# Attention in a graph network: GpSimd's first gathers move one stage ahead, its additions behind the last gather

## The chip, the cores and the metric

One Trainium2 chip, one core. The metric is the device time of the whole program in microseconds, median of several runs. The program has five engines that work side by side, each through its own list of instructions: TensorE (PE; its weight loads are shown as PEld), VectorE (DVE), ScalarE (ACT), GpSimd (POOL) and SyncE (SP). They wait for each other through semaphores.

## The reference, cut to what matters

A graph of 3125 nodes and 103125 edges, sorted by target, passes through four layers. The change lies in the third, graph attention with two heads (`n` nodes, `src` and `tgt` the ends of an edge):

```
h = _layernorm(x, ln1_g, ln1_b)
q, k, v = h @ Wq + bq, h @ Wk + bk, h @ Wv + bv        # each [n, 2, 64]
e = (edge_attr @ We).reshape(-1, HEADS, C)
alpha = jnp.sum(q[tgt] * (k[src] + e), axis=-1) / math.sqrt(C)
amax = jax.ops.segment_max(alpha, tgt, num_segments=n)
ex = jnp.exp(alpha - amax[tgt])
den = jax.ops.segment_sum(ex, tgt, num_segments=n)
a = ex / (den[tgt] + 1e-08)
agg = jax.ops.segment_sum(a[:, :, None] * (v[src] + e), tgt, num_segments=n)
out = agg.reshape(n, HC) @ Wp + bp + x
...                                                     # layer norm, two dense layers with gelu, second residual
```

## The kernel before

The program is a row of stages. A stage is one block; it ends when every engine has drained, and GpSimd's part of that ending releases the others. Around the change stand `stage_layer1`, `stage_attend_tables`, `stage_attend`, `stage_nodes`.

**`stage_attend_tables`** stores the normed rows `hn` to the table `x_t` in DRAM (SP, L1382, semaphore `x_out`), folds the key, value and edge weights, computes the queries of all nodes on TensorE in groups, and stores them to `q_t`. ScalarE loads the source indices and VectorE makes the shifted keys for a later stage. GpSimd sets `pair_w` and the unused rows of `q_all` to zero (ScalarE's first copy waits for that), makes an iota, takes the largest absolute value over the partitions (`partition_all_reduce` of `gm` into `gall`), and adds two bias rows to `h` and `xs` (three additions on [128, 1600], L1415 to L1419) that only `stage_nodes` reads.

**`stage_attend`** takes the edges in 403 tiles of 256 (`T1`), and the target nodes in 49 blocks of 64 (`J2`). A visit is a tile with a block that it touches; there are 451 (`V2`). A tile needs the table row of each edge's source. Two ways lead to it:

- *Fetched* tiles (339, `FETCHED`): GpSimd issues two indirect DMAs of 128 rows each (L1594) from `x_t` into a ring `rows` of 64 tiles (`RT`).
- *Picked* tiles (two in every twelve from tile 22 on): TensorE picks the rows out of an fp16 table in SBUF by one-hot matmuls (L1645), with masks that VectorE makes. That table is scaled by the maximum `gall`; VectorE's `split()`, run once in the loop's step 3, makes it.

TensorE runs one loop over steps `i` from -2. In step `i` it turns tile `i + 2` (transposes of a fetched tile, L1620), turns the weights of visit `i - 3` (L1625), scores visit `i` (masks L1634, product L1637), does its part of the picks, and sums visit `i - 5` (L1655, which raises `summed`). VectorE takes maxima and rescales (L1741 to L1761), ScalarE takes exponentials and copies.

Before a gather, GpSimd waits for two things:

```
if n >= R:
    po.wait_ge(turned, step_of_tile(FETCHED[n - R]))
wait(po, summed, t - RT + J2)
```

The first keeps it at most 8 fetched tiles ahead of TensorE (R = 8, the semaphores `landed_g[n % R]` count landings). The second keeps a slot of the ring until the visits that may use its old tile are summed: for tile `t`, visit `t - 16` and all before it.

TensorE starts once VectorE has set the ring's column of ones, some constants and the accumulator (semaphore `init`).

Of the kernel before, what the change touches and what calls it, by code (L numbers as in the profile page):

```python
# [17 lines left out]
P = 128  # L18
NODES = 3125
EDGES = 103125  # L20
D = 64
# [1030 lines left out]
def stage_layer1(nc, m, halves, wts, biases, g1, b1, keep, at_in, we, wq, wk, wv, wp, bq, bk, bv):  # L1052


    with ExitStack() as ctx:
# [125 lines left out]
        @block.gpsimd  # L1181
        def _(po):
            for l in range(3):
                po.wait_ge(m.max_in, 3 + l)
                po.partition_all_reduce(gall, gm, P, bass.bass_isa.ReduceOp.max).then_inc(m.max_out, 1)
# [129 lines left out]
SUM_BEHIND = 5  # L1315
PICK_AHEAD = 4
STREAM_LOADS = 16 * (J1 // 4 + 3)
LATE_LOADS = (16 * (J1 // 4 + 4), 16 * (J1 // 4 + 1))
# [31 lines left out]

def gathers_before(n):

    return -(-(len(FETCHED) - n % R) // R) * 16


def stage_attend_tables(nc, m, keep, s_in, x_out, q_out, w_in, w1, w2, w3, bp, bb2, b3, g2, b2, b1, x_t, q_t, src, keys_t):

    with ExitStack() as ctx:
        sem = lambda n: ctx.enter_context(nc.semaphore(n))
        take = Take(m.big)  # L1360
        take.at = keep["end"]
        late = keep["end"] + JPAD + P + RT * 2 * XW + RT * TE - JN * P
        q_all = m.big[:, late:late + JN * P].rearrange("p (j n) -> p j n", j=JN)
# [3 lines left out]
        w_out = keep["w_out"]  # L1367
        hn, xs, h = m.node(2), m.node(0), m.node(3)
        pair_w, rows, cols = keep["pair_w"], keep["rows"], keep["cols"]
# [6 lines left out]
        nodes_in = lambda g: len(chunks(g)) * P  # L1376
        gm, gall, downI = m.colsN[:, 7, 0:1], m.colsN[:, 7, 1:2], m.colsN[:, 7, 8:9].bitcast(I32)
        block = ctx.enter_context(nc.Block())
# [24 lines left out]
        @block.gpsimd  # L1403
        def _(po):
            po.memset(pair_w, 0.0).then_inc(s_zero, 1)
            po.wait_ge(s_zero, 1)
            po.memset(q_all[D + DE:P, :, :], 0.0).then_inc(s_zero, 1)
            po.wait_ge(s_zero, 2)
            po.iota(downI, pattern=[[0, 1]], base=-CENTER, channel_multiplier=-1).then_inc(s_zero, 1)
            po.wait_ge(s_zero, 3)  # L1410
            po.wait_ge(m.max_in, 6)
            po.partition_all_reduce(gall, gm, P, bass.bass_isa.ReduceOp.max).then_inc(m.max_out, 1)
            po.wait_ge(m.max_out, 6)
            po.wait_ge(w_in, WEIGHTS_IN)
            po.tensor_tensor(h, h, along(rows[:, 0:D], NCH), ALU.add).then_inc(s_zero, 1)  # L1415
            po.wait_ge(s_zero, 4)
            po.tensor_tensor(xs, xs, along(rows[:, D:2 * D], NCH), ALU.add).then_inc(s_zero, 1)
            po.wait_ge(s_zero, 5)
            po.tensor_tensor(xs, xs, h, ALU.add)  # L1419

# [34 lines left out]
        @block.scalar  # L1455
        def _(act):
            act.dma_start(srcI, src.rearrange("(p f) -> p f", p=P)).then_inc(m.first_landed[0], 16)
            act.wait_ge(s_zero, 2)

            def copy_hT(g):  # L1460
                n = nodes_in(g)
                act.wait_ge(turned, g + 1)
                wait(act, q_done, g - 1)
                nc.scalar.copy(hT[g % 2][:, 0:n], m.PB[g % 2][0:D, 0:n]).then_inc(copied, 1)

            def take_q(g):
                n = nodes_in(g)
                act.wait_ge(x_done, g + 1)
                j = slice(2 * GROUP * g, 2 * GROUP * g + n // BD)
                nc.scalar.copy(q_all[0:XW, j, 0:BD], m.PB[4 + g % 2][0:XW, 0:n].rearrange("p (j d) -> p j d", d=BD)).then_inc(x_taken0, 1)  # L1470

            for g in range(NG + 2):
                if g < NG:
                    copy_hT(g)
                if g >= 2:
                    take_q(g - 2)

        @block.vector
        def _(dve):
            dve.wait_ge(s_wt, 1)  # L1480
            dve.tensor_copy(u_k[:, 0:D], m.PB[6][:, 0:D])
# [8 lines left out]
            dve.tensor_scalar(shifted[:, 0, :], srcI, float(-CENTER), None, ALU.add).then_inc(s_keys, 1)  # L1490
            dve.tensor_reduce(gm, hn.rearrange("p a d -> p (a d)"), op=ALU.max, axis=X, apply_absolute_value=True).then_inc(m.max_in, 1)
            dve.wait_ge(s_zero, 2)
            for g in range(NG + 1):
# [17 lines left out]
def stage_attend(nc, m, keep, x_out, q_out, ea, ea_t, src, x_t, q_t):  # L1511
# [4 lines left out]
    with ExitStack() as ctx:  # L1516
# [6 lines left out]
        iota2 = take(P // 2).bitcast(F16)  # L1523
        rows = take(RT * 2 * XW).rearrange("p (t s c) -> p t s c", t=RT, s=2)
        XF = take(RT * TE).rearrange("p (t e) -> p t e", t=RT)
# [20 lines left out]
        table = m.node(1).rearrange("p a d -> p (a d)").bitcast(F16).rearrange("p (a s d) -> p a s d", a=NCH, s=2)  # L1546
        gall, downI = m.colsN[:, 7, 1:2], m.colsN[:, 7, 8:9].bitcast(I32)

        init = sem("av_init")
        turned = sem("av_turned")  # L1550
        copied = sem("av_copied")
# [35 lines left out]
        def _(po):  # L1587
            po.wait_ge(x_out, 16)
            for n, t in enumerate(FETCHED):
                if n >= R:  # L1590
                    po.wait_ge(turned, step_of_tile(FETCHED[n - R]))
                wait(po, summed, t - RT + J2)
                for s in range(2):
                    po.indirect_dma_start(rows[:, t % RT, s, 0:D], None, x_t.rearrange("a p c -> (a p) c"), bass.IndirectOffsetOnAxis(  # L1594
                        ap=m.src2[:, s, t:t + 1], axis=0)).then_inc(m.landed_g[n % R], 16)

        @block.tensor
        def _(pe):
            pe.wait_ge(init, 1)
            own = Walk(nc, m, "slot", mybir.EngineType.PE)  # L1600
            for i in range(-TURN_AHEAD, V2 + SUM_BEHIND):
                t, u = i + TURN_AHEAD, i - P_BEHIND
# [12 lines left out]
                elif t < T1:  # L1615
                    n = fetched_before(t)
                    pe.wait_ge(m.landed_g[n % R], landed(n, 2))
                    pe.wait_ge(m.landed_e[t % R], landed(t))
# [7 lines left out]
                if u < V2:  # L1626
                    ins.then_inc(turned, 1)
                v = i
                if 0 <= v < V2:
# [67 lines left out]
        def _(dve):  # L1697
# [3 lines left out]
            for hd in range(HEADS):  # L1701
                dve.tensor_copy(iota2[:, hd * BD:(hd + 1) * BD], m.iotaH[:, 0:BD])
            dve.memset(acc, 0.0).then_inc(init, 1)
            dve.wait_ge(init, 1)
            chain = m.dve_step.on(dve)
            own = Walk(nc, m, "block", mybir.EngineType.DVE)

# [8 lines left out]
            def split():  # L1716
# [6 lines left out]
                for half in range(2):  # L1723
                    dve.tensor_copy(comb[0:D, half * D:(half + 1) * D], m.ident[0:D, 0:D])
                    dve.tensor_copy(comb[D:P, half * D:(half + 1) * D], m.ident[D:P, D:P])
                chain(dve.tensor_scalar(wexp, gall.bitcast(I32), 0x7F800000, None, ALU.bitwise_and))
                chain(dve.tensor_scalar(wexp, wexp, float(87 << 23), None, ALU.max))
# [283 lines left out]
def stage_messages(nc, m, keep, w1, w_out, b_out, o_in, ef_t, keys_t, g_t):  # L2011

    with ExitStack() as ctx:
# [153 lines left out]
        def _(dve):  # L2167
# [30 lines left out]
            for i in range(-1, V2 + 3):  # L2198
# [3 lines left out]
                if 0 <= t < T1 and not on_pe(t):  # L2202
                    n = pool_tiles(t)
                    dve.wait_ge(m_done, t + 1)
                    dve.wait_ge(m.landed_g[n % R], 2 * gathers_before(n) + landed(n, 2))
                    if n >= 4:
# [179 lines left out]
```

## Time and profile before

| | us |
|---|---|
| median of three runs | 3171.59 (3167.34 to 3190.34) |
| the profiled execution | 3176.52 |
| its span, first to last instruction | 3174.7 |
| TensorE busy | 2736.6 (86%) |
| VectorE busy | 2285.4 (72%) |
| GpSimd busy | 1526.0 (48%) |
| GpSimd's attention gathers (L1594), 678 | 649.1 |

The table is of one profiled execution except for its first line. Busy shares are means over stages with different limits, so they say nothing about which engine limits one stage. Waits of single instructions, and windows of a stage, do.

### The profile page before, as it was taken

How to read it: one execution, taken by the hardware profiler on the slowest of the kernel's cores; microseconds unless marked ns; L12 is line 12 of the kernel's file. 1: busy time of each engine (PE TensorE's matmuls, PEld its weight loads, DVE VectorE, ACT ScalarE, POOL GpSimd, SP SyncE). 2: the span in 40 equal slices, each digit the busy share in tenths (PEclk: the TensorE clock that was granted, in tenths of full speed). 3: DMA queues.
4: the chain of work that ended last, by engine and by line, in shares of the span. 5: the costliest groups of instructions: out<-in, count | busy, mean ns of one | idle time of the engine just before them, and what ended most of it. 6: DMA issues, size and time to landing. Idle time of an engine off the chain costs nothing. (4 is left out here: it accounts for less than half of the span.)

```text
span 3174.7 us, 71147 instructions
## 1 busy us (share of the span) xinstructions
PE 2736.6 (86%) x18837; PEld 1836.6 (58%) x18837; DVE 2285.4 (72%) x6904; ACT 1621.8 (51%) x4717; POOL 1526.0 (48%) x1572
## 2 busy tenths in 40 slices
PE   2777777799998499759999999999968999999998
PEld 1566665355554244437777777777854555555456
DVE  5999998566665322658888888888877777767662
ACT  1688888033332000025666665566655666656566
POOL 2133121044443000057777777777107777777770
PEclk6999999899999799869999999999978999999995
DMA  1122222056667755543443434343205555544440
GB/s 38 71 92 89 88 90 95 11 192 202 207 201 256 265 237 236 237 108 87 89 88 86 87 87 87 86 92 84 56 14 130 129 126 131 131 118 123 118 108 13
DMA packets 447868, 379.79 MB, mean 120 GB/s; under 512 B 174248, under 2 KB 385800, under 8 KB 447528
## 3 DMA queue, kind: packets, MB, share of 16 engines
q1 hardware_dynamic: 398104, 318.26, 32.6%
q0 software_dynamic: 39872, 42.55, 6.6%
q10 hardware_dynamic: 9552, 14.75, 1.3%
q8 instruction: 177, 2.90, 0.4%
q14 instruction: 163, 1.34, 0.1%
HBM read 288.32 MB, written 87.03 MB: 118 GB/s over the span
## 5 line engine op out<-in xcount | busy, mean ns | idle before, releaser
L1594 POOL DMA_INDIRECT big<-row_table,src x678 | 649.1, 957 | 207.4 <-issue 164.1
L2082 POOL DMA_INDIRECT big<-message_table,src x542 | 555.0, 1024 | 229.2 <-issue 156.1
L2121 PE MATMUL banks<-big 128*128 128x512 f16 x1650 | 425.5, 380 | 23.2 <-DVE big L2214 14.5
L2214 DVE TENSOR_SCALAR big<-big 128x2048 f16<-128x2048 f16 (+2 forms) x396 | 420.0, 1061 | 0.6 <-DMA big<-shifted_keys 0.3
L507 PE MATMUL banks<-work 128*128 128x226 f16 x1197 | 312.4, 261 | 104.8 <-ACT banks L538 43.8
L899 PE MATMUL banks<-big,work 128*128 128x512 f16 (+1 forms) x1750 | 347.8, 357 | 17.0 <-DVE work L1041 17.0
L964 POOL TENSOR_TENSOR work<-work 128x400 f16<-128x400 f32 x196 | 180.2, 945 | 273.7 <-DVE work L1033 213.9
L508 PE MATMUL banks<-work 128*128 128x200 f16 x1197 | 300.6, 251 | 0.0
L1637 PE MATMUL banks<-big 97*128 x902 | 299.5, 414 | 0.1
L509 PE MATMUL banks<-work 128*128 128x200 f16 x1197 | 298.6, 249 | 0.0
L450 POOL COPY work<-work 128x100 f16<-128x100 f16 x120 | 103.2, 867 | 364.1 <-DVE work L473 345.0
L1680 ACT ACTIVATE big<-big 128x1 f32<-128x1 f32 x451 | 91.5, 203 | 341.3 <-DVE big L1752 328.6
L899 PEld LDWEIGHTS banks<-big,work 128*128 128x128 f16 x1750 | 157.2, 101 | 186.6 <-DVE work L1041 17.3
L2158 ACT ACTIVATE big<-iotaH,rel 128x64 f32<-128x64 f16 x902 | 258.6, 334 | 5.5 <-DVE big L2173 3.9
L2130 PEld LDWEIGHTS banks<-big 128*64 128x64 f32 x1804 | 148.9, 145 | 186.4 <-issue 185.6
L1115 PE MATMUL banks<-big,work 128*128 128x512 f16 x900 | 202.7, 386 | 55.8 <-DVE work L1199 51.7
L1741 DVE TENSOR_REDUCE big<-banks 128x1 f32<-128x256 f32 x451 | 189.2, 420 | 76.3 <-PE banks L1637 64.6
L2121 PEld LDWEIGHTS banks<-big 128*128 128x128 f16 x1650 | 152.0, 98 | 132.9 <-DVE big L2214 21.3
L1645 PE MATMUL banks<-work 128*128 128x512 f16 x800 | 225.6, 379 | 0.0
L928 ACT CAST work<-work 128x400 f16<-128x400 f32 x196 | 100.8, 525 | 237.1 <-DMA work<-weights_dense 236.1
L2130 PE MATMUL banks<-big 128*64 x1804 | 213.0, 244 | 9.2 <-issue 3.2
L2208 DVE TENSOR_TENSOR big<-banks,big 128x128 f32<-128x128 f32 x271 | 77.7, 287 | 189.3 <-PE banks L2114 156.8
(373 smaller groups left out, 6264.1 us busy)
## 6 DMA issues: line engine op xcount, KB each, us to landing
big<-weights_halves SPq DMA_DIRECT2D x10, 6400.0 KB, 24.1
big<-shifted_keys SPq DMA_DIRECT2D x66, 640.0 KB
weights_dense<-work SPq DMA_DIRECT2D x196, 200.0 KB, 1.9
work<-weights_dense SPq DMA_DIRECT2D x196, 200.0 KB, 2.7
weights_halves<-work SPq DMA_DIRECT2D x98, 400.0 KB, 2.8
big<-q_table SPq DMA_DIRECT2D x451, 64.0 KB
big<-in_ef SPq DMA_DIRECT2D x403, 64.0 KB
big<-in_ea SPq DMA_DIRECT2D x403, 32.0 KB
```

What stands on the lines that cost most here:

```text
L507: pe.matmul(to(CW, CW + CAW), rows[:, 0, t, :], cols[:, t, :], start=False, stop=True, skip_group_check=True)
L508: pe.matmul(to(0, CW), rows[:, 1, t, :], cols[:, t, 0:CW], start=False, stop=True, skip_group_check=True)
L509: pe.matmul(to(0, CW), rows[:, 2, t, :], cols[:, t, 0:CW], start=False, stop=True, skip_group_check=True).then_inc(vis_done, 1)
L899: ins = pe.matmul(m.PB[c % 4][:, 0:width(c)], z[k][:, a, :, :], m.counts(c)[:, a, :], start=(a == 0), stop=(a == NCH - 1))
L1594: po.indirect_dma_start(rows[:, t % RT, s, 0:D], None, x_t.rearrange("a p c -> (a p) c"), bass.IndirectOffsetOnAxis(ap=m.src2[:, s, t:t + ...
L1637: pe.matmul(psS[v % 3], qT[v % R][0:XW, :], XF[0:XW, bass.ds(slot, 1), :].rearrange("p t e -> p (t e)"), start=False, stop=True).then_inc( ...
L1645: pe.matmul(psH, table[:, a, :, :].rearrange("p s d -> p (s d)"), hot[n % AHOT], start=(a == 0), stop=(a == NCH - 1)).then_inc(hot_used, 1)
L2082: po.indirect_dma_start(G[n % R][:, s, :], None, g_t.rearrange("a p c -> (a p) c"), bass.IndirectOffsetOnAxis(ap=m.src2[:, s, t:t + 1], ax ...
L2121: pe.matmul(psH[q % 2], table[:, a, :, :].rearrange("p s d -> p (s d)"), hot[:, 2 * TE * a:2 * TE * (a + 1)], start=(a == 0), stop=(a == N ...
L2130: ins = pe.matmul(psA[v % 3], oh[v % 4][:, s, :], M[:, bass.ds(slot, 1), s, :].rearrange("p t c -> p (t c)"), start=(s == 0), stop=(s == 1))
L2158: ins = nc.scalar.activation(away[v % 2][:, s, :], m.iotaH[:, 0:BD], ACT.Abs, bias=m.rel2[:, s, v:v + 1], scale=-1.0)
L2214: dve.tensor_scalar(hot[:, 2 * TE * a:2 * TE * (a + n)], key[q % 2][:, 0:n, :], place[:, BATCHES.index((a, n)):BATCHES.index((a, n)) + 1], ...
```

## The change

- GpSimd's gathers of the first 16 fetched tiles (`EARLY = 2 * R`) are issued in `stage_attend_tables`, behind the wait for `x_out`. The ring `rows` gets one place for both stages (`rows_ring`); the tables stage's own buffers move behind it.
- The later gathers stay in `stage_attend`. The first of their two waits is now 16 tiles back instead of 8; the second is as it was. Two successive tiles share a landing semaphore, and TensorE waits for both of them (`rows_landed`).
- The three additions move from the tables stage to behind the last gather in `stage_attend`.
- The reduction over partitions leaves GpSimd: TensorE transposes `gm` to one row, VectorE takes its maximum, a matmul with a row of ones spreads it again, and `split()` copies it from PSUM.
- The zeroing of `pair_w` moves to VectorE, that of the unused rows of `q_all` goes, and the iota moves to GpSimd's list in `stage_layer1`.

The diff, cut to its core:

```diff
 # stage_layer1, gpsimd
+            po.iota(m.colsN[:, 7, 8:9].bitcast(I32), pattern=[[0, 1]], base=-CENTER, channel_multiplier=-1)
             for l in range(3):
...
+EARLY = 2 * R
+MAXIMA = 5
...
-def gathers_before(n):
-
-    return -(-(len(FETCHED) - n % R) // R) * 16
+def rows_landed(n):
+
+    return sum(n // 2 % R == u // 2 % R for u in range(min(n // 2 * 2 + 2, len(FETCHED)))) * 32
+
+def gather_rows(po, m, rows, x_t, n, t):
+
+    for s in range(2):
+        po.indirect_dma_start(rows[:, t % RT, s, 0:D], None, x_t.rearrange("a p c -> (a p) c"), bass.IndirectOffsetOnAxis(
+            ap=m.src2[:, s, t:t + 1], axis=0)).then_inc(m.landed_g[n // 2 % R], 16)
 # stage_attend_tables, gpsimd
-            po.memset(pair_w, 0.0).then_inc(s_zero, 1)
-            po.wait_ge(s_zero, 1)
-            po.memset(q_all[D + DE:P, :, :], 0.0).then_inc(s_zero, 1)
-            po.wait_ge(s_zero, 2)
-            po.iota(downI, pattern=[[0, 1]], base=-CENTER, channel_multiplier=-1).then_inc(s_zero, 1)
-            po.wait_ge(s_zero, 3)
-            po.wait_ge(m.max_in, 6)
-            po.partition_all_reduce(gall, gm, P, bass.bass_isa.ReduceOp.max).then_inc(m.max_out, 1)
-            po.wait_ge(m.max_out, 6)
-            po.wait_ge(w_in, WEIGHTS_IN)
-            po.tensor_tensor(h, h, along(rows[:, 0:D], NCH), ALU.add).then_inc(s_zero, 1)
-            po.wait_ge(s_zero, 4)
-            po.tensor_tensor(xs, xs, along(rows[:, D:2 * D], NCH), ALU.add).then_inc(s_zero, 1)
-            po.wait_ge(s_zero, 5)
-            po.tensor_tensor(xs, xs, h, ALU.add)
+            po.wait_ge(x_out, 16)
+            for n, t in enumerate(FETCHED[0:EARLY]):
+                gather_rows(po, m, rows_t, x_t, n, t)
 # scalar
-            act.wait_ge(s_zero, 2)
-
 # vector
+            dve.memset(pair_w, 0.0).then_inc(s_zero, 1)
...
 # stage_attend, gpsimd
-            po.wait_ge(x_out, 16)
             for n, t in enumerate(FETCHED):
-                if n >= R:
-                    po.wait_ge(turned, step_of_tile(FETCHED[n - R]))
+                if n < EARLY:
+                    continue
+                po.wait_ge(turned, step_of_tile(FETCHED[n - EARLY]))
                 wait(po, summed, t - RT + J2)
-                for s in range(2):
-                    po.indirect_dma_start(rows[:, t % RT, s, 0:D], None, x_t.rearrange("a p c -> (a p) c"), bass.IndirectOffsetOnAxis(
-                        ap=m.src2[:, s, t:t + 1], axis=0)).then_inc(m.landed_g[n % R], 16)
+                gather_rows(po, m, rows, x_t, n, t)
+            h, xs, row = m.node(3), m.node(0), keep["rows"]
+            po.tensor_tensor(h, h, along(row[:, 0:D], NCH), ALU.add).then_inc(added, 1)
+            po.wait_ge(added, MAXIMA + 1)
+            po.tensor_tensor(xs, xs, along(row[:, D:2 * D], NCH), ALU.add).then_inc(added, 1)
+            po.wait_ge(added, MAXIMA + 2)
+            po.tensor_tensor(xs, xs, h, ALU.add)
 # tensor
+            pe.transpose(psH[0:1, 0:P], gm, m.ident[:, :]).then_inc(s_max, 1)
             for i in range(-TURN_AHEAD, V2 + SUM_BEHIND):
...
-                    pe.wait_ge(m.landed_g[n % R], landed(n, 2))
+                    pe.wait_ge(m.landed_g[n // 2 % R], rows_landed(n))
...
+                if i == 1:
+                    pe.wait_ge(s_max, MAXIMA + 2)
+                    pe.matmul(psH[:, 0:1], one_row, gtop, start=True, stop=True).then_inc(s_max, 1)
 # vector
+            dve.wait_ge(s_max, MAXIMA + 1)
+            dve.tensor_reduce(gtop, psH[0:1, 0:P], op=ALU.max, axis=X).then_inc(s_max, 1)
...
+                dve.wait_ge(s_max, MAXIMA + 3)
+                chain(dve.tensor_copy(gall, psH[:, 0:1]))
```

## Rows read from the trace of the kernel before

**Rows 1.** Windows by stage; busy us (count) by engine, PEclk, DMA share, GB/s.

```profile
1346.00:1384.00 38.00, 20.29 (x74) 8.67 (x74) 13.16 (x26) 7.08 (x14) 16.84 (x7) 0.68 0.54 152
1384.00:1423.00 39.00, 23.57 (x102) 18.16 (x102) 27.41 (x97) 12.61 (x39) 29.19 (x31) 0.59 0.36 75
1423.00:2241.00 818.00, 771.25 (x5541) 618.31 (x5540) 686.88 (x3521) 495.89 (x1687) 620.09 (x649) 1.00 0.40 87
2241.00:2313.00 72.00, 69.45 (x543) 63.63 (x542) 65.49 (x361) 44.40 (x161) 0.01 (x1) 1.00 0.15 43
```

**Rows 2.** Groups by line, 1423 to 2241: count, busy us, mean ns, idle before.

```profile
L1594 POOL DMA_INDIRECT big<-row_table,src x649 | 620.6, 956 | 197.9 <-issue 155.5 <-PE banks L1655 22.9 <-PE banks L1625 19.5
...
L1620 PE MATMUL banks<-ident,big 128*97 128x128 f32 x652 | 127.0, 276 | 21.2 <-issue 14.4 <-ACT work L1675 6.5
```

**Rows 3.** Waits of GpSimd, 1423 to 2241: us in total, times, longest.

```profile
POOL big L1594 <- PE banks L1655: 22.9, 75, 0.3
```

**Rows 4.** Timeline of GpSimd, around the tables stage's end: start us, us, instruction.

```profile
1373.36 3.54 POOL L1415 TENSOR_TENSOR work<-work 128x1600 f32<-128x1600 f32 x1 [7.35 <-issue]
...
1380.60 3.55 POOL L1419 TENSOR_TENSOR work<-work 128x1600 f32<-128x1600 f32 x1
1385.12 1.19 POOL L1594 DMA_INDIRECT big<-row_table,src  x1 [0.97 <-POOLq L1358]
```

**Rows 5.** GpSimd's drains ending the tables, attention, messages stages: ns, start.

```profile
L1358 POOLq DRAIN  x1: 3636/3636/3636, 1380.6 to 1380.6; - x1
...
L1516 POOLq DRAIN  x1: 19684/19684/19684, 2227.4 to 2227.4; - x1
...
L2013 POOLq DRAIN  x1: 18859/18859/18859, 3081.9 to 3081.9; - x1
```

**Rows 6.** Timeline of GpSimd: last gathers of the attention and messages stages.

```profile
2239.72 0.94 POOL L1594 DMA_INDIRECT big<-row_table,src  x1 [0.30 <-issue]
...
3096.36 0.94 POOL L2082 DMA_INDIRECT big<-message_table,src  x1 [0.30 <-issue]
```

**Rows 7.** DMA issues, 1340 to 1420: count, size, median us to landing.

```profile
row_table<-work SPq DMA_DIRECT2D x1, 800.0 KB, 8.3
```

**Rows 8.** Timeline of TensorE, VectorE and GpSimd, start of attention.

```profile
1391.62 1.17 PE L1620 MATMUL banks<-ident,big 128*97 128x128 f32 x4 [21.88 <-DVE big L1703]
...
1399.89 0.71 PE L1620 MATMUL banks<-ident,big 128*97 128x128 f32 x2 [1.20 <-ACT big L1672]
...
1401.57 0.71 PE L1620 MATMUL banks<-ident,big 128*97 128x128 f32 x2
...
1403.49 2.11 DVE L1721 MEMSET big<- 1x512 f32 x4 [0.16 <-issue]
...
1415.47 1.01 PE L1655 MATMUL banks<-big 128*128 x4
...
1428.68 0.94 POOL L1594 DMA_INDIRECT big<-row_table,src  x1 [0.30 <-issue]
...
1456.94 0.58 PE L1655 MATMUL banks<-big 128*128 x4
...
1466.52 0.94 POOL L1594 DMA_INDIRECT big<-row_table,src  x1 [0.30 <-PE banks L1655]
```

**Rows 9.** Groups of TensorE by line, 1431 to 1444.

```profile
L1620 PE MATMUL banks<-ident,big 128*97 128x128 f32 x12 | 2.5, 290 | 1.0 <-issue 1.0
```

**Rows 10.** Timeline of TensorE: turns of tiles 399, 400, 401 and 402.

```profile
2236.47 0.39 PE L1620 MATMUL banks<-ident,big 128*97 128x128 f32 x2
...
2237.92 0.39 PE L1620 MATMUL banks<-ident,big 128*97 128x128 f32 x2
...
2239.79 0.43 PE L1620 MATMUL banks<-ident,big 128*97 128x128 f32 x2 [0.25 <-ACT work L1675]
...
2242.42 0.43 PE L1620 MATMUL banks<-ident,big 128*97 128x128 f32 x2 [0.96 <-issue]
```

**Rows 11.** GpSimd's copy at L450 over the program: ns min/median/max, span.

```profile
L450 POOL COPY work<-work x120: 264/800/3589, 87.3 to 535.3; 128x100 f16<-128x100 f16 x120
```

More of the change, by code:

```diff
@@ L1348, in step_of_weights, with rows_before, rows_ring @@
     return v + P_BEHIND + TURN_AHEAD + 1
-def gathers_before(n):
-    return -(-(len(FETCHED) - n % R) // R) * 16
+def rows_landed(n):
+    return sum(n // 2 % R == u // 2 % R for u in range(min(n // 2 * 2 + 2, len(FETCHED)))) * 32
+def rows_before(k):
+    return sum(u // 2 % R == k for u in range(len(FETCHED))) * 32
+def rows_ring(m, keep):
+    at = keep["end"] + JPAD + P
+    return m.big[:, at:at + RT * 2 * XW].rearrange("p (t s c) -> p t s c", t=RT, s=2)
+def gather_rows(po, m, rows, x_t, n, t):
+    for s in range(2):
+        po.indirect_dma_start(rows[:, t % RT, s, 0:D], None, x_t.rearrange("a p c -> (a p) c"), bass.IndirectOffsetOnAxis(
+            ap=m.src2[:, s, t:t + 1], axis=0)).then_inc(m.landed_g[n // 2 % R], 16)
 def stage_attend_tables(nc, m, keep, s_in, x_out, q_out, w_in, w1, w2, w3, bp, bb2, b3, g2, b2, b1, x_t, q_t, src, keys_t):
@@ L1360, in stage_attend_tables @@
         take = Take(m.big)
-        take.at = keep["end"]
-        late = keep["end"] + JPAD + P + RT * 2 * XW + RT * TE - JN * P
+        rows_t = rows_ring(m, keep)
+        take.at = keep["end"] + JPAD + P + RT * 2 * XW
+        late = take.at + RT * TE - JN * P
         q_all = m.big[:, late:late + JN * P].rearrange("p (j n) -> p j n", j=JN)
@@ L1367, in stage_attend_tables @@
         w_out = keep["w_out"]
-        hn, xs, h = m.node(2), m.node(0), m.node(3)
+        hn = m.node(2)
         pair_w, rows, cols = keep["pair_w"], keep["rows"], keep["cols"]
@@ L1376, in stage_attend_tables @@
         nodes_in = lambda g: len(chunks(g)) * P
-        gm, gall, downI = m.colsN[:, 7, 0:1], m.colsN[:, 7, 1:2], m.colsN[:, 7, 8:9].bitcast(I32)
+        gm = m.colsN[:, 7, 0:1]
         block = ctx.enter_context(nc.Block())
@@ L1490, in _ @@
             dve.tensor_scalar(shifted[:, 0, :], srcI, float(-CENTER), None, ALU.add).then_inc(s_keys, 1)
-            dve.tensor_reduce(gm, hn.rearrange("p a d -> p (a d)"), op=ALU.max, axis=X, apply_absolute_value=True).then_inc(m.max_in, 1)
-            dve.wait_ge(s_zero, 2)
+            dve.tensor_reduce(gm, hn.rearrange("p a d -> p (a d)"), op=ALU.max, axis=X, apply_absolute_value=True)
             for g in range(NG + 1):
@@ L1523, in stage_attend @@
         iota2 = take(P // 2).bitcast(F16)
-        rows = take(RT * 2 * XW).rearrange("p (t s c) -> p t s c", t=RT, s=2)
+        rows = rows_ring(m, keep)
+        take(RT * 2 * XW)
         XF = take(RT * TE).rearrange("p (t e) -> p t e", t=RT)
@@ L1546, in stage_attend @@
         table = m.node(1).rearrange("p a d -> p (a d)").bitcast(F16).rearrange("p (a s d) -> p a s d", a=NCH, s=2)
-        gall, downI = m.colsN[:, 7, 1:2], m.colsN[:, 7, 8:9].bitcast(I32)
+        gm, gall, downI = m.colsN[:, 7, 0:1], m.colsN[:, 7, 1:2], m.colsN[:, 7, 8:9].bitcast(I32)
+        one_row, gtop = m.colsN[0:1, 0:6, :].rearrange("p k a -> p (k a)")[:, 0:P], m.colsN[0:1, 6, 0:1]
         init = sem("av_init")
+        s_max, added = m.max_in, m.max_out
         turned = sem("av_turned")
@@ L1702, in _ @@
                 dve.tensor_copy(iota2[:, hd * BD:(hd + 1) * BD], m.iotaH[:, 0:BD])
+            dve.memset(one_row, 1.0)
             dve.memset(acc, 0.0).then_inc(init, 1)
@@ L2204, in _ @@
                     dve.wait_ge(m_done, t + 1)
-                    dve.wait_ge(m.landed_g[n % R], 2 * gathers_before(n) + landed(n, 2))
+                    dve.wait_ge(m.landed_g[n % R], rows_before(n % R) + landed(n, 2))
                     if n >= 4:
```

## The prediction

> **What bounds the kernel now.** I read the windows by stage first, then one stretch by groups, then GpSimd's waits. The attention stage (1384 to 2313 us) has three parts [rows 1]: a start of some 40 us, a long even part, and a tail from 2241 us in which no more rows are gathered. In the even part TensorE is busy 771 of 818 us, which looks like the bound. The groups of that part say otherwise [rows 2]: GpSimd's 649 gathers take 620.6 us, and all the 197.9 us between them is split into gaps of 0.3 us, 155.5 of it waiting for nothing; no gap put down to TensorE is longer [rows 3]. So GpSimd issues back to back, one gather every 1.26 us (818.5 us over 649), from 1385.1 to 2239.7 us [rows 4, 6], and never waits for TensorE. TensorE in turn waits 21.2 us ahead of L1620, the turn of a gathered tile. GpSimd is the bound by a hair: were its gathers all there, TensorE would gain at most these 21.2 us. In the tail VectorE is busy 65.5 of 72 us and sets the pace.
>
> **The start of the chain.** In the tables stage GpSimd does its additions last and is the last engine [rows 4]: the third addition ends at 1380.60 + 3.55 = 1384.15 us, its drain at the stage's end at 1380.6 + 3.64 = 1384.2 [rows 5]. The first gather follows at 1385.12.
>
> **The change, part by part.**
>
> Early gathers. They wait for the row table's store, issued at 1346.0 and landed 8.3 us later [rows 7], so at 1354.3. 32 gathers by 1.26 us, without the last gap, are 40.0 us: the last ends at about 1394.3. Then comes the drain. Behind the last attention gather (2239.72 + 0.94 = 2240.7, [rows 6]) it ran on to 2227.4 + 19.7 = 2247.1 [rows 5], 6.4 us longer; behind the last message gather (3097.3) to 3100.8, 3.5 us longer. I take 6.4, the same instruction. The stage then ends at 1400.7 instead of 1384.2: 16.5 us later (13.6 with the shorter drain). All that leaves GpSimd's list there (two memsets, the iota, the reduction, the three additions) was hidden or is in this difference. A code load ahead of the gathers, of the kind that shows as 7.35 us before the first addition [rows 4], isn't shown for a gather behind the reduction; between 0 and 7.35, I take 0, since it fits into the 8.3 us of the store. VectorE's new memset, and the iota that moves into the layer before (GpSimd only waits there between its reductions) cost nothing on the path.
>
> The start of attention. TensorE's first turn comes at 1391.62 now [rows 8]; + 16.5, and some 0.3 for the new transpose ahead of it (estimate from the 0.3 of one 128x128 matmul of [rows 8]): + 16.8. From there TensorE no longer waits for gathers. Tile 4 was turned 8.3 us after the first turn; with 1.2 for the first two and 1.7 a step (1399.89 to 1401.57) it can be at 4.6, so 3.7 us sooner. VectorE's `split`, which starts 3.6 us behind it (1403.49) and on whose end step 6 waits, moves along.
>
> The wait that takes over. From tile 16 on GpSimd waits for `summed`, visit t - 16, because a slot of the ring of 64 tiles comes free no sooner; that wait stood there before and was met in time. Visit t - 16 is summed in TensorE's step t - 11. Tile 17 needs step 6, behind `split`: it ended at 1415.47 + about 1.0 = 1416.5, now 1416.5 + 16.8 - 3.7 = 1429.6, against 1428.68 at which that gather was issued [rows 8]: + 0.9. So GpSimd, having finished at 1394, stands still for some 30 us but for tile 16, and the whole head start of 40 us is spent. Tile 36 needs step 25: ended at 1456.94 + 0.58 = 1457.5; now + 16.8 - 3.7, less the 1.0 us that TensorE waited for tiles 17 to 21 [rows 9] = 1469.6, against 1466.52: + 3.1. Later tiles aren't held: TensorE alone needs (818 - 21.2) / 818 of GpSimd's pace and draws away. **Gathers end 3.1 us later.** Bounds: with the 3.5 us drain 2.9 less; with 3 us either way for the half clock of this stretch (0.59 over [rows 1], second line), -3 to + 6.
>
> Semaphores in pairs. TensorE now waits for both tiles of a pair. In the even part this delays the last pair ahead of two picked tiles by about one step, and TensorE catches up. At the end tile 400 waits for 401's rows, which it now gets at 2239.79 [rows 10] instead of at 2237.92; 401 follows a step of 1.45 us later at 2241.2, 402 at 2242.7 instead of 2242.42: + 0.3 (0 to 2).
>
> The additions in the tail. 3 x 3.55 = 10.65 us of GpSimd begin at about 2243.5; the 70 us up to the stage's end hide them from GpSimd's side. The question is VectorE, the bound there. No row shows a long GpSimd operation beside VectorE's two-input ones. The nearest is GpSimd's copy at L450 [rows 11]: 0.26 us at best, 3.59 beside a run of VectorE's two-input operations, so one of them shuts the other out; there GpSimd was the one to wait. Between 0 (GpSimd always yields) and 10.65 (VectorE stands through all three) I take the middle, 5.3, since the row shows the exclusion but not this order.
>
> A rule stands beside this row. The Trainium skill, "SBUF — State Buffer", section "Who interferes with whom", says that the port pair these engines share is an exclusive lock, held for a whole instruction by whichever starts first, and that a VectorE instruction with two SBUF inputs contends with a GpSimd one that reads SBUF. The 3.59 us of L450 agrees. By the rule the middle is too low and the term would be that of rival 2, for a time of 3183.5; by the order that the row shows it would be 0, for 3175.
>
> Maximum on TensorE. A transpose, a one-row reduction, a matmul and a copy of [128,1] take the place of a reduction that was hidden in the tables stage. The transpose is in the 16.8; the others run beside the first turns, and the copy lengthens `split` by a small operation, which I cost at nothing (at most the 0.3 of the transpose).
>
> **Sum.** 3.1 + 0.3 + 5.3 = 8.7 us on the profiled execution's 3176.5 (span 3174.7): 3185.2. That execution lies 4.9 above the median of the runs (3171.6; 3167 to 3190), so 3180. One per cent, about what a measurement of this kernel can tell from no change, is 31.7 us: the bounds are 3139.9 and 3203.3.
>
> **Rivals.**
>
> 1. GpSimd isn't held at tiles 17 to 36 (the clock rises at once, `split` comes much sooner), and TensorE becomes the bound. Then its start at + 16.8, less 3.7, less the 21.2 of gather waits, is -8.1; with 0.3 and 5.3, -2.5: 3169. For it: the waits at L1620 are real. Against: the wait for step 6 lies behind `split`, which no gather shortens. Even with no later stage end at all it gives -19.3, 3152: TensorE's own work forbids the 40 us.
>
> 2. VectorE is shut out by every addition: each, of 3.55 us, holds it from its next two-input instruction on, about half a step (0.7 us of 1.45, [rows 10]) in, so 3 x (3.55 - 0.7) = 8.5 instead of 5.3: 3183.5. Its opposite, GpSimd always yields: 3175. I give the two 0.35 and 0.2 of the forecast's 0.84.
>
> 3. Slower: the early gathers meet the stores of the query table. The DMA engines' mean share over the tables stage is 0.54 [rows 1], more in its second half; if the gathers' queue backs up until 1373 us, where the additions begin today [rows 4], GpSimd ends at 1413 instead of 1394, + 19. For it: 4096 small packets are added to that stretch. Against: gathers never slowed beside a share of 0.40. With the full 10.65 the time is 3.1 + 19 + 0.3 + 10.65 = 33 more, 3205; it decides from about 18 us lost there.
>
> 4. The change doesn't do what it says (the early gathers can't start before the stage is nearly over): nothing speaks for it, as the indices are ready long before.
>
> **How the numbers follow.** Forecast, with the tail anywhere between its ends (rival 2 and its opposite in it): 0.84, 3168 to 3192. Rival 1: 0.07, 3152 to 3169. Rival 3: 0.07, 3190 to 3210, the larger half beyond 1%. The rest 0.02. With the spread of the runs, the range is 3160 to 3200; faster by over 1% 0.03, within 0.90, slower 0.07.
>
> **What the profile would show.** Gathers from about 1354 to 1394 us; the tables stage ending near 1401; the first turn near 1408; GpSimd idle with TensorE's L1655 as releaser until about 1430; gathers back to back again, ending near 2243; three additions right behind, with VectorE's L1747 or L1712 stretched to some us beside them. I am wrong if the gathers of the tables stage come slower than 1.3 us each, if GpSimd resumes before 1422 or is still held after 1500, or if the even part runs at another pace than 1.26 us a gather.

## The result, and the profile after

| | kernel before | changed kernel |
|---|---|---|
| median of 20 runs each, same chip | 3177.68 us (3167.34 to 3192.05) | 3193.01 us (3184.96 to 3208.4) |
| ratio, 95% interval | | 1.0049 (1.0035 to 1.0062) |
| the profiled execution | 3176.52 us | 3199.87 us, span 3198.1 |

The change costs half a per cent, some 15 us; the forecast was 3180 us, 8.7 more than the median of the three runs known then. Of the 23 us between the two profiled executions not all belongs to the change, so I cut both into stages. A stage runs from the moment VectorE is let go at the end of one block to the next such moment. First the kernel before, then the changed one. Each row gives the event's duration (21 ns, three times) and then its time; the rows end the stages layer 1, tables, attention, nodes and messages, in this order:

```profile
L1055 DVEq EVENT_SEMAPHORE  x1: 21/21/21, 1345.9 to 1345.9; - x1
L1358 DVEq EVENT_SEMAPHORE  x1: 21/21/21, 1384.4 to 1384.4; - x1
L1516 DVEq EVENT_SEMAPHORE  x1: 21/21/21, 2312.9 to 2312.9; - x1
L1773 DVEq EVENT_SEMAPHORE  x1: 21/21/21, 2376.7 to 2376.7; - x1
L2013 DVEq EVENT_SEMAPHORE  x1: 21/21/21, 3141.3 to 3141.3; - x1
```

```profile
L1055 DVEq EVENT_SEMAPHORE  x1: 21/21/21, 1349.6 to 1349.6; - x1
L1379 DVEq EVENT_SEMAPHORE  x1: 21/21/21, 1400.9 to 1400.9; - x1
L1524 DVEq EVENT_SEMAPHORE  x1: 21/21/21, 2326.9 to 2326.9; - x1
L1797 DVEq EVENT_SEMAPHORE  x1: 21/21/21, 2390.3 to 2390.3; - x1
L2037 DVEq EVENT_SEMAPHORE  x1: 21/21/21, 3164.6 to 3164.6; - x1
```

I divide attention at the end of the last gather (its start plus its duration). The same was done for each kernel that ran below. All stage times are of one profiled execution each, in us, good to 0.1; "three terms" is the sum of tables, attention to the last gather and tail, less the 967.0 of before, and "timed" is the ratio's distance from 1, times 3178. Each ratio is to the kernel before timed on the same chip: e1 to e4 share one set of its runs, e5 to e7 another, e8 and e9 a third. There were 6 runs of e6, e8 and e9 and 12 of each other experiment.

| kernel | tables | attention, to the last gather | tail | messages | three terms | ratio (95%) | timed |
|---|---|---|---|---|---|---|---|
| before | 38.5 | 856.3 | 72.2 | 764.6 | 0 | 1 | 0 |
| changed | 51.2 | 843.3 | 82.7 | 774.3 | +10.3 | 1.0049 (1.0035 to 1.0062) | +15.6 |
| e1_no_gate | 51.4 | 841.6 | 82.7 | 777.1 | +8.7 | 1.0021 (1.0003 to 1.0038) | +6.7 |
| e2_adds_vector | 53.4 | 842.8 | 72.2 | 745.6 | +1.5 | 0.9984 (0.9962 to 1.0007) | -5.1 |
| e3_early_6 | 29.1 | 844.6 | 83.3 | 765.7 | -9.9 | 0.9975 (0.9954 to 0.9996) | -7.9 |
| e4_tail_additions_alone | 30.4 | 856.9 | 84.1 | 768.6 | +4.4 | 1.0027 (1.0007 to 1.0047) | +8.6 |
| e5_changed_again | 50.2 | 843.9 | 83.3 | 768.8 | +10.5 | 1.0030 (1.0009 to 1.0051) | +9.5 |
| e6_vector_and_early_6 | 32.2 | 844.9 | 71.8 | 752.3 | -18.0 | 0.9899 (0.9864 to 0.9934) | -32.1 |
| e7_additions_in_pieces | 50.2 | 843.2 | 78.7 | 773.7 | +5.1 | 1.0018 (0.9993 to 1.0043) | +5.7 |
| e8_before_adds_vector | 30.8 | 857.5 | 74.1 | 755.6 | -4.6 | 0.9968 (0.9943 to 0.9994) | -10.2 |
| e9_vector_early_6_no_gate | 30.0 | 842.9 | 72.2 | 764.3 | -21.8 | 0.9915 (0.9891 to 0.9939) | -27.0 |

So the changed kernel pays 12.8 us in the tables stage, gets 13.0 back up to the last gather, and pays 10.5 in the tail. The stages ahead (+3.7) and the messages (+9.7) make up the rest of the 23 us; what they are is taken up with e5 and e8.

The windows by stage of the changed kernel, cut at its own stages (columns as in [rows 1]):

```profile
1349.70:1400.90 51.20, 21.64 (x74) 8.68 (x74) 13.36 (x27) 7.23 (x14) 30.49 (x32) 0.63 0.50 133
1400.90:1440.00 39.10, 24.57 (x143) 20.59 (x144) 31.85 (x125) 15.25 (x50) 9.29 (x10) 0.72 0.30 65
1440.00:2244.00 804.00, 763.10 (x5487) 610.02 (x5485) 678.15 (x3490) 490.55 (x1671) 609.21 (x637) 1.00 0.40 88
2244.00:2327.00 83.00, 73.94 (x560) 67.36 (x557) 76.30 (x370) 45.95 (x166) 10.94 (x5) 0.94 0.14 39
```

TensorE, VectorE and ScalarE do no more in the tables stage than before (21.6, 13.4, 7.2 us against 20.3, 13.2, 7.1 in [rows 1]); the stage is only longer. GpSimd's timeline tells why, and what became of the head start (the first and the last of the 32 early gathers, and the next with a wait longer than 0.3 us):

```profile
1357.90 1.19 POOL L1373 DMA_INDIRECT big<-row_table,src  x1 [104.05 <-DMA row_table<-work]
...
1396.89 0.94 POOL L1373 DMA_INDIRECT big<-row_table,src  x1 [0.30 <-issue]
1420.15 0.94 POOL L1373 DMA_INDIRECT big<-row_table,src  x1 [22.32 <-PE banks L1674]
...
1430.46 1.03 POOL L1373 DMA_INDIRECT big<-row_table,src  x1 [8.12 <-PE banks L1641]
...
1444.03 0.99 POOL L1373 DMA_INDIRECT big<-row_table,src  x1 [1.17 <-PE banks L1641]
```

The drains of the engines at the stage's end (duration in ns, start):

```profile
L1379 DVEq DRAIN  x1: 490/490/490, 1372.3 to 1372.3; - x1
...
L1379 SPq DRAIN  x1: 7/7/7, 1379.5 to 1379.5; - x1
L1379 POOLq DRAIN  x1: 17795/17795/17795, 1382.9 to 1382.9; - x1
```

VectorE is done at 1372.8, SyncE at 1379.5, GpSimd at 1382.9 + 17.8 = 1400.7: the stage waits 21 us for gathers alone. And having issued them, GpSimd stands still for 22.3 + 8.1 us, as the wait for `summed` holds it at tiles 16 and 17. (The profile names TensorE's sum, L1674, for the first and the turn behind it, L1641, for the second; that it is the wait for `summed` in both is shown by e1, where it is left out.)

The tail, on GpSimd and then on VectorE:

```profile
2243.24 0.94 POOL L1373 DMA_INDIRECT big<-row_table,src  x1 [0.30 <-issue]
2251.16 3.55 POOL L1606 TENSOR_TENSOR work<-work 128x1600 f32<-128x1600 f32 x1 [6.97 <-issue]
2254.78 3.56 POOL L1608 TENSOR_TENSOR work<-work 128x1600 f32<-128x1600 f32 x1
2258.42 3.61 POOL L1610 TENSOR_TENSOR work<-work 128x1600 f32<-128x1600 f32 x1
```

```profile
2250.84 0.25 DVE L1734 TENSOR_SCALAR work<-big,rel 128x128 bf16<-128x128 f16 x1
2251.07 0.16 DVE L1771 TENSOR_TENSOR big<-big 128x1 f32<-128x1 f32 x1
2251.14 3.62 DVE L1734 TENSOR_SCALAR work<-big,rel 128x128 bf16<-128x128 f16 x1
2254.68 0.14 DVE L1776 TENSOR_TENSOR big<-big 128x1 f32<-128x1 f32 x1
2254.75 0.30 DVE L1782 SCALAR_TENSOR_TENSOR big<-big,banks 128x97 f32 x1
2254.98 0.14 DVE L1785 TENSOR_SCALAR big<-big 128x1 f32 x1
2255.04 0.41 DVE L1765 TENSOR_REDUCE big<-banks 128x1 f32<-128x256 f32 x1
2255.37 3.02 DVE L1734 TENSOR_SCALAR work<-big,rel 128x128 bf16<-128x128 f16 x1
...
2258.55 3.50 DVE L1776 TENSOR_TENSOR big<-big 128x1 f32<-128x1 f32 x1
```

Each addition holds one VectorE instruction until it ends: 3.62 instead of 0.25, 3.02 instead of 0.25, 3.50 instead of 0.15, together 9.5 us beyond their usual times. TensorE waits for it, as a window of just these 11 us shows (first row: TensorE 3.87 us busy, mean granted clock 0.72; over the whole tail before it was 69.45 of 72 at 1.00 [rows 1]). Right behind the additions TensorE has work again, and the clock stands at 0.50, the lower of its two levels (1.2 GHz), until 2266 (second row):

```profile
2251.10:2262.10 11.00, 3.87 (x22) 2.66 (x20) 11.00 (x11) 0.84 (x4) 10.72 (x3) 0.72 0.08 24
2262.10:2266.10 4.00, 3.52 (x15) 3.28 (x16) 3.43 (x20) 2.47 (x9) 0.00 (x0) 0.50 0.00 0
```

There VectorE in turn waits for TensorE's products (L1656, 1.16 us a pair at this clock, 0.65 at the full one) at two of its steps:

```profile
2265.38 0.43 DVE L1765 TENSOR_REDUCE big<-banks 128x1 f32<-128x256 f32 x1 [0.57 <-PE banks L1656]
...
2267.04 0.42 DVE L1765 TENSOR_REDUCE big<-banks 128x1 f32<-128x256 f32 x1 [0.33 <-PE banks L1656]
```

The 9.5 us and these 0.9 make 10.4 of the tail's 10.5.

### The profile page after: what moved, and what is told of

It is laid out like the page before. It is cut to its first block and busy times, and to the rows that moved or that the text cites. A ratio compares the mean times of both kernels' runs of the same rounds, so it can differ in the third digit from the quotient of the medians.

```text
span 3198.1 us, 71147 instructions
## 1 busy us (share of the span) xinstructions
PE 2735.7 (86%) x18840; PEld 1832.8 (57%) x18840; DVE 2289.0 (72%) x6908; ACT 1618.5 (51%) x4717; POOL 1517.4 (47%) x1569
## 3 DMA queue, kind: packets, MB, share of 16 engines
q1 hardware_dynamic: 398104, 318.26, 32.3%
## 5 line engine op out<-in xcount | busy, mean ns | idle before, releaser
L2106 POOL DMA_INDIRECT big<-message_table,src x542 | 564.5, 1042 | 228.9 <-issue 153.6
L2238 DVE TENSOR_SCALAR big<-big 128x2048 f16<-128x2048 f16 (+2 forms) x396 | 418.4, 1057 | 0.7 <-PE banks L2145 0.2
L1656 PE MATMUL banks<-big 97*128 x902 | 297.7, 412 | 0.0
L450 POOL COPY work<-work 128x100 f16<-128x100 f16 x120 | 91.0, 763 | 376.9 <-DVE work L473 357.8
L1765 DVE TENSOR_REDUCE big<-banks 128x1 f32<-128x256 f32 x451 | 189.5, 420 | 65.3 <-PE banks L1656 53.7
```

The source lines that it names most:

```text
L1656: pe.matmul(psS[v % 3], qT[v % R][0:XW, :], XF[0:XW, bass.ds(slot, 1), :].rearrange("p t e -> p (t e)"), start=False, stop=True).then_inc( ...
L2106: po.indirect_dma_start(G[n % R][:, s, :], None, g_t.rearrange("a p c -> (a p) c"), bass.IndirectOffsetOnAxis(ap=m.src2[:, s, t:t + 1], ax ...
L2238: dve.tensor_scalar(hot[:, 2 * TE * a:2 * TE * (a + n)], key[q % 2][:, 0:n, :], place[:, BATCHES.index((a, n)):BATCHES.index((a, n)) + 1], ...
```

## The experiments

Ratios, intervals and stage times are in the table above.

**e1_no_gate.** Is the wait that ended the head start also what bounds the stage?

```diff
-                wait(po, summed, t - RT + J2)
+                if t >= RT:
+                    wait(po, summed, t - RT + J2)
```

> The changed kernel, but GpSimd no longer waits for `summed` ahead of the tiles 17 to 63, whose slots of the ring hold no older tile. In the changed kernel it stood still from 1398 to 1430 us but for tile 16. Theory (that wait used up the head start, but TensorE is nearly the bound): GpSimd resumes at about 1409, when TensorE has turned the first tile, some 19 us sooner than 1430.5, and then is held by `turned` instead, time after time; TensorE gains at most the 7.3 us that it waits at its turns in the even part of the changed kernel, so 3 to 8 us less than the changed kernel, a ratio to the kernel before of 1.002 to 1.004. Rival (GpSimd is still the bound of the even part): the whole 19 us come back, 0.999.

The theory held in its mechanism and at the edge of its size. GpSimd resumes at 1404.3, 8.4 us behind this run's stage end (19.3 in the changed kernel, and 29.6 at tile 17), and is then stopped by the other wait, the one for `turned`:

```profile
1404.26 1.00 POOL L1373 DMA_INDIRECT big<-row_table,src  x1 [11.45 <-PE banks L1637]
...
1520.86 0.94 POOL L1373 DMA_INDIRECT big<-row_table,src  x1 [14.50 <-PE banks L1642]
```

By the time of the second row it is the full 16 tiles ahead of TensorE and can go no further. All that TensorE makes of it is 1.7 us of attention (by the timed runs + 6.7 against + 15.6 and + 9.5 of the changed kernel; the intervals overlap). With the gathers there, TensorE isn't free: its wait for ScalarE ahead of the products of a picked tile was 4.5 us in the even part of the kernel before (first row below), and is 14.7 in the changed kernel (second) and 14.7 here. At its turns TensorE waited 21.2 us before [rows 2] and 7.3 in the changed kernel (third row; 7.5 here): 13.9 less there, 10.2 more at this place. That the one turned into the other is a reading of these sums; the sums of all its idle time fit it, 46.8 us of 818 before and 40.9 of 804 in the changed kernel, by the windows.

```profile
PE banks L1612 <- ACT big L1694: 4.5, 10, 0.5
```

```profile
PE banks L1628 <- ACT big L1713: 14.7, 32, 0.5
```

```profile
L1636 PE MATMUL banks<-ident,big 128*97 128x128 f32 x644 | 124.9, 276 | 7.3 <-issue 7.0
```

**e2_adds_vector.** What do the additions in the tail cost?

```diff
 # stage_attend, gpsimd
-            po.tensor_tensor(h, h, ...)       # and the two on xs
 # stage_attend_tables, vector, at the end
+            dve.wait_ge(w_in, WEIGHTS_IN)
+            dve.tensor_tensor(h, h, along(rows[:, 0:D], NCH), ALU.add).then_inc(s_zero, 1)
+            dve.wait_ge(s_zero, 2)
+            dve.tensor_tensor(xs, xs, along(rows[:, D:2 * D], NCH), ALU.add).then_inc(s_zero, 1)
+            dve.wait_ge(s_zero, 3)
+            dve.tensor_tensor(xs, xs, h, ALU.add)
```

> The changed kernel, but the three additions on [128, 1600] are made by VectorE at the end of its list in the tables stage, where it has nothing to do from 1373 to 1401 us, instead of by GpSimd behind the last gather of attention. Theory (in the tail each GpSimd addition shuts VectorE out, as three stretched VectorE instructions of 3.0 to 3.6 us show): the stretch from the last gather to the end of attention falls from 82.7 us to about 73, the time by 9 to 10, a ratio to the kernel before of 1.002. Rival (VectorE had that much slack in the tail, and the longer tail comes from the later gathers): 0 to 2 us, 1.0045. If VectorE's additions slow the early gathers beside them, the tables stage ends later than 1401 by up to 5 us.

The theory held: the tail is back at 72.2 us, so the whole 10.5 was the additions'. VectorE makes each in half the time that GpSimd took:

```profile
1376.16 1.82 DVE L1519 TENSOR_TENSOR work<-work 128x1600 f32<-128x1600 f32 x1
1378.01 1.82 DVE L1521 TENSOR_TENSOR work<-work 128x1600 f32<-128x1600 f32 x1
1379.87 1.83 DVE L1523 TENSOR_TENSOR work<-work 128x1600 f32<-128x1600 f32 x1
```

The tables stage grew by 2.2 us (the 32 gathers took 32.3 us of GpSimd beside them, against 30.5). The timed gain against the changed kernel, 15.6 + 5.1, is twice the expected one. The messages stage, which the edit doesn't touch, is 29 us shorter in this profile; see e8.

**e3_early_6.** Do 16 early tiles bring more than 6?

```diff
-            for n, t in enumerate(FETCHED[0:EARLY]):
+            for n, t in enumerate(FETCHED[0:HEAD]):          # HEAD = 6
 ...
-                if n < EARLY:
+                if n < HEAD:
                     continue
-                po.wait_ge(turned, step_of_tile(FETCHED[n - EARLY]))
+                if n >= EARLY:
+                    po.wait_ge(turned, step_of_tile(FETCHED[n - EARLY]))
```

> The changed kernel, but only 6 of the 16 early tiles are gathered in the tables stage, the other 10 first thing in attention, without a wait for `turned`. Theory (the early gathers pay for every microsecond by which they make the tables stage longer, and win nothing, since GpSimd is held at tile 17 anyway): the tables stage ends with SyncE, at about 1379.5 us instead of 1400.9; GpSimd reaches tile 17 at about 1408, when step 6 of TensorE is summed at about 1409, so that nothing is held for long; all that follows moves by 21 us, a ratio to the kernel before of 0.998. Rival (TensorE needs the 16 tiles at its start, and waits for them now): the first turn comes sooner, but TensorE waits 10 us or more at its turns before 1440, and less than 10 us are won, 1.002 or more.

The theory held: the stage ends with SyncE (1374.2 in this run, GpSimd at 1352.5 + 19.2 = 1371.7), 22.1 us shorter, and the way to the last gather is 844.6 instead of 843.3. Ten more early tiles bring 1.3 us and cost 22. (No other number of early tiles was tried.)

```profile
L1380 POOLq DRAIN  x1: 19179/19179/19179, 1352.5 to 1352.5; - x1
...
L1380 SPq DRAIN  x1: 7/7/7, 1374.2 to 1374.2; - x1
```

**e4_tail_additions_alone.** The same three additions, behind the last gather of the kernel before (the lines moved as in the change, nothing else).

> The kernel before, with one part of the change: the three additions go behind the last gather of attention; reduction, gathers, semaphores as before. Theory: the tables stage ends about 8 us sooner (GpSimd's additions set its end at 1384.4; SyncE is done some 30 us after its start, at 1376), and the tail of attention is 9 to 10 us longer; so the ratio to the kernel before is 1.000 to 1.001. Rival (the additions cost nothing in the tail): the 8 us are won, 0.9975. The messages stage, which took 764.6 us in the kernel before and 774.3 in the changed one, shows here, with the old semaphores, whether it scatters by itself.

The tables stage is 8.1 us shorter as expected, the tail 11.9 longer, 2 to 3 us more than the theory said; the timed ratio, 1.0027, lies above the expected 1.000 to 1.001 as well. The same three stretches, on the same kinds of VectorE's instructions at other places of its round:

```profile
2242.97 2.66 DVE L1712 TENSOR_SCALAR big<-big,rel 128x128 bf16<-128x128 f16 x1
...
2245.78 3.50 DVE L1752 TENSOR_TENSOR big<-big 128x1 f32<-128x1 f32 x1
...
2249.83 3.13 DVE L1712 TENSOR_SCALAR work<-big,rel 128x128 bf16<-128x128 f16 x1
```

They hold VectorE for 8.6 us beyond the usual times. The 2 to 3 us more came, at least in part, ahead of the additions, which begin at 2242.0: TensorE stood still before its last turn, and its granted clock was 0.50 from 2238 to 2242 (1.00 all through this part before [rows 1]):

```profile
2237.88 0.71 PE L1620 MATMUL banks<-ident,big 128*97 128x128 f32 x2 [2.21 <-issue]
```

With the old semaphores the messages stage took 768.6 us here against 764.6: it moves by 4 us without them.

**e5_changed_again.** The changed kernel unedited, with another set of runs.

> The changed kernel as it is, once more. Theory (three terms and no more: tables stage 12.8 us longer, attention up to the last gather 13.0 shorter, its tail 10.5 longer, from the two profiles): 10.3 us more than the kernel before, a ratio of 1.0033. Rival (the change also makes the messages stage some 10 us longer, as 774.3 and 777.1 us in two profiles with its semaphores against 764.6 suggest; 745.6 and 765.7 in two others with the same semaphores speak against it): 15 to 20 us, 1.005 to 1.006.

The theory is the nearer one: 9.5 us by the timed runs, and the messages stage at 768.8. The interval (3 to 16 us) doesn't shut the rival's 15 out by itself. The first set's 15.6 lies 5 above the three terms, this one 1 below. The 23 us between the first two profiles were 10.3 of the three terms and 13 ahead of and behind them, of which this profile, without any edit, shows 9.

**e6_vector_and_early_6.** The edits of e2 and e3 together.

> The changed kernel with two edits that were tried one by one: the three additions on VectorE at the end of its list in the tables stage, and only 6 early tiles there. Theory: the terms add. The tables stage ends with VectorE's third addition some 33 us after its start instead of 38.5 (-6), attention up to the last gather takes 844.6 us instead of 856.2 (-11.6), the tail is that of the kernel before (-0.1): 17.5 us less than the kernel before, a ratio of 0.9945. Rival (the two gains are one and the same, as the tail or the start is covered by other work): no better than either alone, 0.9975.

The terms add: -18.0 by the profile against the -17.5 expected. The timed gain is 32 us; -18.0 would be a ratio of 0.9943, just outside its interval; the messages stage is 12 us shorter than before in this profile. See e8.

**e7_additions_in_pieces.** Is it the length of one GpSimd instruction that hurts?

```diff
-            po.tensor_tensor(h, h, along(row[:, 0:D], NCH), ALU.add).then_inc(added, 1)
+            for a in parts:                                   # five slices of 5
+                ins = po.tensor_tensor(h[:, a], h[:, a], along(row[:, 0:D], 5), ALU.add)
+            ins.then_inc(added, 1)
 # the two on xs alike
```

> The changed kernel, but each of the three additions behind the last gather is cut into five of [128, 320]. Theory (an addition shuts VectorE out from the next instruction that collides with it until it ends, so a short one costs a short wait, and VectorE runs some instructions between two of them): the additions take longer in all, no VectorE instruction is stretched beyond about 0.8 us, and the steps of the tail absorb a part: from the last gather to the end of attention 77 to 81 us instead of 82.7, a ratio to the kernel before of 1.001 to 1.003. Rival (VectorE loses what GpSimd adds, however it is cut): 82 to 84 us, 1.0033 to 1.005.

The theory held: the tail took 78.7 us, 4 less. GpSimd now takes 12.5 us in all instead of 10.7 (the five pieces of the first addition in the first row below), and no VectorE instruction takes longer than 0.93, with free instructions between. The timed runs alone, 1.0018 (0.9993 to 1.0043), don't tell the two apart.

```profile
2248.09 4.13 POOL L1608 TENSOR_TENSOR work<-work 128x320 f32<-128x320 f32 x5 [7.31 <-issue]
```

```profile
2248.92 0.87 DVE L1777 TENSOR_TENSOR big<-big 128x1 f32<-128x1 f32 x1
2249.71 0.93 DVE L1740 TENSOR_SCALAR work<-big,rel 128x128 bf16<-128x128 f16 x1
2250.56 0.86 DVE L1782 TENSOR_TENSOR big<-big 128x1 f32<-128x1 f32 x1
2251.35 0.30 DVE L1788 SCALAR_TENSOR_TENSOR big<-big,banks 128x97 f32 x1
```

**e8_before_adds_vector.** The kernel before with VectorE's three additions (as in e2, with `s_wo` as their semaphore).

> The kernel before, with the three additions on VectorE at the end of its list in the tables stage instead of on GpSimd; gathers, reduction and semaphores as before. It asks why the messages stage took 745.6 and 752.3 us in the profiles of the two kernels with VectorE's additions, and 764.6 to 777.1 in the others. Theory (it only scatters, by how many of its gathers meet a run of VectorE's long scalings): the tables stage ends some 32 us after its start instead of 38.5, the rest is as before, messages at 760 to 777 us; a ratio to the kernel before of 0.998. Rival (without GpSimd's additions the messages stage is shorter for good): messages at 755 us or less, and 16 to 20 us in all, 0.994 to 0.995.

Neither was right as written: messages took 755.6 us, just above the rival's bound and below the theory's range, and the ratio, 0.9968, lies between the two as well. The tables stage got 7.7 us shorter (1.2 more than expected). The tail took 74.1 us without an addition in it: as in e4, TensorE stood still ahead of its last turn (2.05 us), and its granted clock was 0.67 over the 5 us from 2240.

**e9_vector_early_6_no_gate.** The edits of e6 and e1 together.

> The kernel with VectorE's additions and 6 early tiles (ratio 0.9899 when it ran), and without the wait for `summed` ahead of the tiles below 64. Theory (with the tables stage that short, that wait holds GpSimd for 1.4 and 2.0 us at most, and TensorE is nearly the bound): 0 to 3 us less, attention at 914 to 917 us; the ratio to the kernel before between 0.987 and 0.990 if the messages stage is short again, 0.993 to 0.995 if that only scatters. Rival (the wait costs more than its two gaps show): attention below 910 us.

Attention took 915.1 us, 1.6 less than in e6: the wait costs what its gaps show and no more. Messages took 764.3, so they aren't short in every such run, and the ratio, 0.9915, lies between the two ranges that were expected. With e6 this is the fastest version, about 1% under the kernel before; the two intervals overlap.

## Why the prediction was right, and where its terms were off

It was right that nothing large comes of it, and for the reason given: the early gathers lengthen the tables stage by almost what they save later. Term by term:

- *Early gathers* (1354.3 to 1394.3 forecast): 8.3 us behind the stage's start and 39.9 long, as worked out, at 1.26 us a gather. *The drain* was taken at 6.4 and took 1400.68 - 1397.83 = 2.85, near the other bound; over the five runs with 32 early gathers it was 2.7 to 2.9, over the three with 12 it was 2.3 to 4.0. So the stage got 12.8 longer and not 16.5. "The same instruction" was the wrong reason for choosing the longer row: behind the same 678 gathers the drain ran on for 6.4 us before and in e8, for 2.9 in e2 and for 4.2 in e6 and e9. What sets it is open.
- *The transpose ahead of the first turn* (+0.3): the first turn came 7.5 us behind the stage's end, 7.2 before; right.
- *The wait that takes over*, for `summed` at tile 17: right in place and size. Counted from the start of the tables stage it resumed 1.9 us sooner than before (80.8 against 82.7); forecast + 0.9, or - 2.8 with the drain as it was. *Gathers end 3.1 later*: the second hold that this rests on, at tile 36, is not in the rows; behind tile 17 they show one of 1.17 us at tile 24 (1444.03) and none longer than 0.31 from there to 1500. The gathers ended 0.2 us sooner (894.5 against 894.7 us from that start to the end of the last gather), which is close to the bound for the short drain, 0.2 later.
- *Semaphores in pairs* (+0.3): nothing to be seen; e2 and e9 have them and a tail of 72.2.
- *Additions in the tail* (5.3, between 0 and 10.65): the step that failed in size. They cost 10.5 and 11.0 in the two profiles of the changed kernel. The middle was taken because the one row of such a pair [rows 11] didn't show who yields. GpSimd, once it has begun, doesn't: its additions took 3.55 to 3.61 us each beside VectorE, as alone [rows 4]. Rival 2, at 8.5, was the right mechanism and about the right size for the time that VectorE is held: 9.5 us in the changed kernel, 8.9 in e5 and 8.6 in e4. It had VectorE caught at its next two-input instruction; four of the six rows shown are a scaling with one tensor input, which is caught as well. What no term had is the stretch behind: TensorE, starved, comes out at a granted clock of 0.50, and VectorE waits for it, 0.9 us in the changed kernel and 1.9 in e5. That the clock makes these waits is read from the rows; no run held the clock up.

Beside these rows stands the Trainium skill, "SBUF — State Buffer", section "Who interferes with whom": it names `tensor_scalar`, in its two-port modes, besides instructions with two SBUF inputs, as one that can take the pair shared with GpSimd, and says that `tensor_reduce` on trn2 never contends. The rows agree: L1734 3.62 and 3.02, L1776 3.50, and the reduction at L1765 beside them at its usual 0.41. Read in full, that list would have put the term near 10 (an estimate: three times the 3.55 of [rows 4], less a little), somewhat above the 8.6 to 9.5 for which VectorE was held.

- *The sum*: + 8.7 forecast. The end of the gathers came 3.3 lower (most of it the drain) and the additions 5.2 higher than their terms; these two errors partly cancel, and the three terms came to + 10.3 and + 10.5. That the sum lies within 2 us of them is in part luck. Of the timed ratios, + 15.6 (11.1 to 19.7) lies just above them and + 9.5 (2.9 to 16.2) holds them.
- *From the profile to the median*, - 4.9: the median of three runs was 3171.6, that of 20 is 3177.7. Of the 13 us between 3180 and 3193 this makes 6 and the terms 1.6; the other 5 lie in no term of the prediction. The messages stage, which differs by that much between profiles of one kernel (774.3 and 768.8), may hold them; no run shows it.

Rival 1, that TensorE becomes the bound, is what e1 made of the kernel, and it shows that the 21.2 us of waits weren't all to be had: with that hold gone, attention to the last gather gained another 1.7 us. Rival 3 didn't come about: the gathers went at 1.26 us each beside the query table's stores. Rival 4 is out by the rows.

What stays open is the messages stage. In the four kernels with the additions on VectorE it took 745.6, 752.3, 755.6 and 764.3 us, in the other seven profiles 764.6 to 777.1, and the four timed ratios lie 5 to 14 us below their three terms, while the others lie 2 below to 5 above. The difference is in the gathers of that stage, which keep GpSimd busy for 564.5 us in the changed kernel and 532.7 in e2; here their single times in the two (ns min/median/max):

```profile
L2106 POOL DMA_INDIRECT big<-message_table,src x542: 940/944/2409, 2391.1 to 3119.6; - x181
```

```profile
L2107 POOL DMA_INDIRECT big<-message_table,src x542: 940/944/1615, 2383.4 to 3080.1; - x181
```

Gathers of over 1.5 us: 1, 8, 10 and 19 in the four, 20 to 30 in the others. That the one goes with the other in these eleven profiles is shown, though the ranges touch. In the changed kernel 28 of the 30 long gathers lie beside a run of VectorE's scalings at L2238 (f16, 0.73 to 1.53 us each), but so do 406 shorter ones. Why an addition 700 us earlier should matter there isn't shown, and no run here takes it apart. Nor is it settled whether the changed semaphores of that stage cost something: without VectorE's additions it took 764.6 and 768.6 us with the old ones, 765.7 to 777.1 with the new.

## What to carry to other kernels

Work moved into an earlier stage is free only up to the moment at which that stage would have ended without it: here 6 early tiles were worth as much as 16, and the other ten cost 22 us. An engine that is idle for 70 us isn't a free place for its work when its instructions can hold up the partner that sets the pace: price the longest single instruction against the partner's queue, cut it, or give it to the partner at a time when that one idles. A wait that ends last isn't yet the bound: e1 took it away and won 1.7 us by the profile.

## What the runs showed of the hardware

- A GpSimd addition on [128, 1600] holds VectorE's f16 to bf16 scaling (0.25 us) and its two-input operations on [128, 1] (0.15) until it ends, up to 3.6 us; instructions that read PSUM (L1765, L1782) run beside it at their usual 0.41 and 0.30, and so does L1785, with one f32 column as its input, at 0.14.
- TensorE's granted clock was 1.00 at the first addition, 0.72 in the mean of the 11 us in which it was busy for 3.87, and 0.50 (1.2 GHz) in the 4 us behind them, in which it was busy for 3.52. Over the tail of the kernel before it was 1.00.
- GpSimd waits 7.0 to 7.4 us for nothing that the profile shows ahead of its first addition behind other work, in the tables stage [rows 4] and behind the last gather (6.97, 7.11, 7.31) alike.
